# The order of scores, weighing of values and row maxima within an attention turn, in a four-layer transformer kernel

**Profile.** One profiled execution on the slowest core, in us unless ns is written; L12 is line 12 of the kernel. 1 busy time (PEld: TensorE's weight loads), 2 busy tenths in 40 slices (PEclk: granted clock), 3 DMA queues, 4 the chain that ended last, 5 costly groups with the idle time before them and its releaser, 6 DMA issues.

```text
span 1045.8 us, 14792 instructions; the slowest of 8 cores (1034.1 to 1045.8 us)
## 1 busy us (share of the span) xinstructions
PE 898.3 (86%) x5883; PEld 559.3 (53%) x5883; DVE 654.6 (63%) x1075; ACT 492.1 (47%) x894; POOL 207.4 (20%) x210
## 2 busy tenths in 40 slices
PE   1846999999887997899999988999689889948977
PEld 1633333333256885533333327888578778836436
DVE  4524799999157484699999708466253664726923
ACT  1311468777734232347877773461125153212753
POOL 2025800000002030580000000001388000305800
PEclk9976999999998998899999999999758999977988
DMA  6256200000050014630000005300622410143200
GB/s 168 62 152 158 72 1 2 3 1 1 2 147 35 1 34 112 163 100 3 2 1 2 1 1 160 42 1 22 138 66 59 119 35 2 50 105 93 59 2 12
DMA packets 21968, 57.14 MB, mean 55 GB/s; under 512 B 4854, under 2 KB 10116, under 8 KB 21899
## 3 DMA queue, kind: packets, MB, share of 16 engines
q1 hardware_dynamic: 16747, 40.76, 15.8%
q0 software_dynamic: 5152, 15.44, 5.5%
HBM read 32.96 MB, written 0.34 MB: 32 GB/s over the span
## 4 chain that ended last, share of the span: by engine, by line
PE 67%; DVE 14%; DMA 8%; SPq 6%; ACT 3%; issue 2%; DVEq 0%; ACTq 0%
PE ps L1333 15%; PE ps L1576 13%; PE ps L1561 11%; PE ps L1531 8%; DVE maxima L1177 4%; SPq L604 4%; PE ps L1669 3%; PE ps L1671 3%; PE ps L1670 3%; DMA k_stack<-low 2%; PE ps L1319 2%; ACT prob L930 2%; DMA q_stack<-neg_parts 2%; PE ps L1447 2%; DMA c_k<-stage 1%
## 5 line engine op out<-in xcount | busy, mean ns | idle before, releaser
L1177 DVE TENSOR_REDUCE maxima<-ps 128x2 f32<-128x1024 f32 x288 | 341.1, 1221 | 95.3 <-PE ps L1531 91.7
L930 ACT ACTIVATE prob<-ps 128x512 f32<-128x512 f32 x576 | 303.1, 601 | 148.9 <-PE ps L1561 146.3
L1576 PE MATMUL ps<-prob,V 128*32 128x512 f32 (+1 forms) x1280 | 175.6, 565 | 0.8 <-ACT prob L930 0.5
L1561 PE MATMUL ps<-q_stack,k_stack 56*128 56x512 f32 x512 | 151.0, 475 | 18.7 <-ACT prob L930 10.4
L1561 PEld LDWEIGHTS ps<-q_stack,k_stack 56*128 56x128 f32 x512 | 66.2, 185 | 149.5 <-ACT prob L930 111.4
L1531 PE MATMUL ps<-k_stack,q_stack 54*128 54x512 f32 x608 | 119.5, 451 | 22.5 <-DMA k_stack<-low 17.5
L1531 PEld LDWEIGHTS ps<-k_stack,q_stack 54*128 54x128 f32 x608 | 57.8, 191 | 65.8 <-DVE maxima L1177 30.5
L949 ACT ACTIVATE hid<-ps 128x512 f32<-128x512 f32 (+1 forms) x63 | 35.7, 567 | 88.9 <-PE ps L1333 77.2
L1669 PE MATMUL ps<-w_hi,hid_hi 128*128 128x288 f32 x234 | 71.3, 305 | 0.0
L1670 PE MATMUL ps<-w_hi,hid_lo 128*128 128x288 f32 x234 | 69.0, 295 | 0.0
L1671 PE MATMUL ps<-w_lo,hid_hi 128*128 128x288 f32 x234 | 69.0, 295 | 0.0
(11 more groups left out here) (168 smaller groups left out, 1481.9 us busy)
## 6 DMA issues: line engine op xcount, KB each, us to landing
ada_tile<-ada_w SPq DMA_DIRECT2D x3, 1944.0 KB
raw<-w_fc POOLq DMA_DIRECT2D x12, 432.0 KB, 4.2
raw<-w_fc POOLq DMA_DIRECT2D x12, 384.0 KB, 5.4
raw<-w_qkv SPq DMA_DIRECT2D x8, 432.0 KB, 11.0
q_stack<-high SPq DMA_DIRECT2D x24, 144.0 KB
k_stack<-high SPq DMA_DIRECT2D x24, 144.0 KB
mods<-mods_scratch SPq DMA_DIRECT2D x3, 864.0 KB, 4.3
raw<-w_fc_x POOLq DMA_DIRECT2D x8, 220.5 KB, 4.0
```

The source lines that it names most:

```text
L930: nc.scalar.activation(prob[:, turn % 2, k], ps[:, u % 3], ACT.Exp, scale=ATTN_SCALE).then_inc(exp_done, 1)
L1177: nc.vector.reduce_max(dst, ps[:, bank:bank + 2], AX_X).then_inc(aux_free, 1)
L1561: ins = nc.tensor.matmul(ps[:, u % 3, j * width:(j + 1) * width], k_of(head, SROWS, slice(kc * P, (kc + 1) * P)), q_of(l, head, SROWS, col ...
L1576: ins = nc.tensor.matmul(ps[TILE_HEADS * j:TILE_HEADS * (j + 1), 7, 0:width], V[:, kc, head * VW:head * VW + TILE_HEADS], prob[:, turn % 2 ...
```

**Timings so far.**

| what | value |
|---|---|
| time, median of 3 runs | 1056.65 us (1045.87 to 1061.3) |
| the profiled execution's own time | 1047.59 us |
| its span, slowest core | 1045.8 us |
| PE, busy share of the span | 86% |
| DVE | 63% |
| ACT | 47% |
| POOL | 20% |
| mean granted TensorE clock, slowest core | 0.930 |

**Reference program.**

```python
# x: (2, 1024, 288), H = 16 heads of 18
h = modulate(layernorm(x), shift_msa, scale_msa)
scores = einsum('blhd,bmhd->bhlm', q * scale, k)
attn = softmax(scores, axis=-1)
o = einsum('bhlm,bmhd->blhd', attn, v)
x = x + gate_msa * (o @ W_proj + b_proj)
h = modulate(layernorm(x), shift_mlp, scale_mlp)
x = x + gate_mlp * (gelu(h @ W_fc1 + b_fc1) @ W_fc2 + b_fc2)
```

**Modification.** In turns with four units the order on TensorE was: scores 0 and 1, the maxima of this turn, scores 2 and 3, weighing of the turn before, other auxiliary items. It becomes: scores 0, 1 and 2, weighing of the turn before, score 3, maxima, other auxiliary items. Turns with two units keep their order. No instruction is added or taken away in turns with four units, and the waits inside the three functions stay as they are. ("times" repeats the matmuls of a maximum in turns with two units only.)

```diff
                         times = 2 if n < GH // UNIT_PARTS[l] and len(items) > 1 else 1
-                        scores(turn, (0, 1))
-                        for item in row_groups:
-                            auxiliary(item, times)
                         if n == 4:
-                            scores(turn, (2, 3))
-                        if turn > 0:
+                            for k in range(3):
+                                scores(turn, (k,))
                             weigh_values(turn - 1)
+                            scores(turn, (3,))
+                            for item in row_groups:
+                                auxiliary(item, times)
+                        else:
+                            scores(turn, (0, 1))
+                            for item in row_groups:
+                                auxiliary(item, times)
+                            if turn > 0:
+                                weigh_values(turn - 1)
                         for item in items[len(row_groups):]:
                             auxiliary(item, times)
```

**Effect.** Run time went up by 2.7%.

| | before | after |
|---|---|---|
| time, median | 1058.97 us (4 runs) | 1080.28 us (4 runs, 1077.14 to 1088.68) |
| ratio to before | | 1.0273, 95% interval 1.0213 to 1.0333 |
| profiled execution's own time, span | 1047.59 us, 1045.8 us | 1081.77 us, 1080.0 us |
| span and granted clock of core 4 | 1034.1 us, 0.937 | 1060.4 us, 0.934 |
| DVE idle ahead of the maxima | 95.3 us | 126.9 us |

The account below looks back on a forecast made before the run. VectorE's idle time, about 20 us, was taken to cap the gain, with a 2.6 us loop setting steady turns. +22 us less some 5 us, written as +15 on 1056.65 us, led to a forecast of 1070 us, range 1045 to 1089.

Parts of the forecast that it names:

- Turns with an item: Split or output turns, 22 in layers 0 and 1: TensorE waits behind the maxima, 1 us of VectorE idle each, +22 us.
- The steady loop: Plain full turns: the new order breaks the loop through score 0 but makes another through the last exponential, again 2.6 us.
- Gain in steady turns: Steady full turns of layers 0 and 1: at most 0.05 us gained a turn, some 5 us in all.
- The sum: Whole kernel: +22 us from third items less some 5 us from steady turns, written as +15 us on 1056.65 us.

**Why the prediction was right, and what its sum left out.**

**Main cause.** In the traces TensorE's matmuls run in the order in which the program gives them, and one that waits holds up those behind it. The new order puts the third item of a turn (the transposes of maxima or of an output) right behind the two matmul groups for the maxima, and the item needs the PSUM bank of the first of them. TensorE therefore waits 0.97 us for a 1.22 us reduction on VectorE, with the next scores and the next weighing behind it. This wait of the item's matmuls isn't in the trace before; after, it stands at every output and every split of the passes with maxima (4.9 us for five of each, in a stretch of 120 us). Turns with an item grew from 3.22 to 4.29 us and from 2.81 to 3.91 us, and there are 22 of them: 24 us. With nothing changed but the item's place, moved behind the maxima in the old order, the same wait came up, the turns took 4.07 and 3.69 us, and the kernel took 1070.83 us, 1.4% over the kernel before. Among cores whose clock was little disturbed (a mean of 0.93 or more) that is 18 of the 21 us that the whole change costs.

**The steady loop: right on the structure.** The prediction said that the new order breaks the loop through score 0, the first exponential, score 3 and the weighing, and makes one of the same parts through the last exponential. Plain turns take 2.61 us before and after. With the fourth unit's exponential cut to half its width in the new order, turns without maxima took 2.39 us, so that loop does set them. For the old order the loop was read from the trace and not tested.

**Gain in steady turns: forecast at up to 0.05 us a turn, 5 us in all; there was none.** VectorE has a little idle time in each turn that looks like something to win, but the loop through ScalarE and TensorE closes at the same 2.61 us. With that loop shortened by 0.22 us, turns with maxima came down by only 0.04 us on average, to 2.57 us, so the side of the maxima was nearly as tight.

**Turns with an item: forecast 1 us each in 22 turns; measured 1.07 to 1.10 us.** This was the term that decided, and it was right in place, number and size: TensorE's wait for the first maximum, with all that stands behind it.

**The sum: too low by about 14 us.** The prediction took 5 us of gain from 22 us of loss, wrote 15 and forecast 1070 us, 13 us over the 1056.65 us measured at first. The ratio puts the loss at 29 us, so the forecast had less than half of it. Its range of 1045 to 1089 us was wide enough to hold the result. It gave slower by over 2% a chance of 0.38 and within 2% one of 0.57; 2.7% slower is the less likely of the two. Some 5 us are the gain that did not come, and 2 us the rest between 17 and 15; with 22 turns at their measured cost, less what the last pass gives back, this gives 23 us.

The remainder goes with TensorE's clock on the slowest core, for which the sum had no term. Cores that had a granted clock of 0.93 or more in their run had a median span of 1062.4 us after and 1041.2 us before (the latter over 13 executions taken beside the experiments): +21 us, near what the items explain. The slowest core of a run had a median span of 1078.5 us, against 1050.4: +28 us. These slowest cores had mean clocks of 0.890 to 0.925 after and 0.908 to 0.932 before. Two things are seen in the traces. The first stands in the changed turns: on five of eight cores after, and on none before, TensorE's clock fell to about half behind a wait at an item, and the plain turn that followed took 3.81 instead of 2.61 us, 4.8 us in all on the core that had most. In the one trace with only the item moved in the old order, the same wait brought no such turn in these passes, so the wait alone does not explain it. The second stands outside them, in the stages behind the attention of layers 0 and 1. In the profiled execution after, core 1 ran the stretch from 350 to 400 us at 0.81 and core 2 of the same die at 1.00 (first row core 1, second core 2; the column behind POOL is the granted clock):

```profile
350.00:400.00 50.00, 50.00 (x271) 44.74 (x271) 29.27 (x64) 15.77 (x25) 8.62 (x10) 0.81 0.06 17
```

```profile
350.00:400.00 50.00, 49.24 (x280) 42.17 (x278) 33.54 (x84) 18.30 (x29) 9.14 (x11) 1.00 0.10 27
```

The two cores ended at 1079.9 and 1062.2 us. 0.81 is neither the full 2.4 GHz nor the 0.50 of 1.2 GHz that other stretches show. The Trainium skill, "TensorE: Matmul & The Clock Gate", section "Seeing it yourself", describes a current limiter at 13/16, 81.2% of the clock, that takes a whole die once three of its cores run dense matmuls. The trace agrees with the level, not with the reach: two cores of this die had 0.81 and two had 1.00. That the new order brings on more of such stretches is not shown: there are four executions after, the stretches seen lie outside the changed turns, and in one execution of the kernel before, of 1074.97 us, two neighbouring cores also had mean clocks of only 0.879 and 0.887. About 7 us of the 28 stay open between the two.

**Which half of the change does it.** With only score 3 moved behind the weighing and the maxima left where they stood, the kernel took 1058.25 us, 0.5% over the kernel before, plain turns 2.61 us. So parting scores 2 and 3 by the weighing costs 0.5% (0.1 to 0.9%), seen only in turns with an item, which took 3.65 and 3.05 us without a wait for a maximum; the rest of the loss comes with the maxima's move to the end of the turn, next to the item.

**What fell on the way.** The theory that the loss would vanish once the item no longer stood behind its own turn's maxima was too simple. Held back to the next turn behind score 3, the item no longer waited for a maximum, but its result, sent by DMA to the first scores of the next pass, came late, and the kernel took 1100.06 us, with a wait of 2.07 us in the last pass of layer 0 and the clock at 0.50 behind it on its slowest core. Held back only to just ahead of the weighing it took 1069.99 us: by the ratio nearly half of the loss was back, but in a pass only 0.7 of 2.1 us, with 0.36 us of the wait left and 0.64 us more in the turn that waits for the DMA. Of the places tried, the old order's is the only one where the item waited for no maximum, its result was in time, and only its own time was added (0.61 and 0.20 us to the turn).

**What to carry to other kernels.**

When work moves within a loop on an engine that takes it in order, follow not only the moved pieces but also the rare item that stood behind them: ask which buffer it needs, when that comes free, and what used to cover the time. Write out the loop that sets the period in the old and in the new order; if both are made of the same parts, the plain turn will not change, and only the rare turns will. Count those turns, cost each by the wait plus the item's own time, and leave room above the sum for the slowest core's clock.

**Hardware behaviour that was not expected.**

- With the item held back behind score 3, the granted clock fell to 0.50 (1.2 GHz) in the last pass of layer 0, right behind a wait of TensorE of 2.07 us. On core 0 it stayed there to the end of the pass, with TensorE's records at 9.48 of 10 us busy and turns of 4.07 us instead of 2.61; on core 2 of the same execution, after the same wait, turns were back at 2.61 us after two.
- In the kernel after, eleven turns on five cores ran at about half the clock (0.52 from 488.4 to 491.4 us on core 4) behind a wait of some 0.97 us, and took 3.81 us; most turns behind such a wait kept to 2.61 us.
- On one die in one execution, two cores ran at a granted clock of 0.81 from 340 to 410 us, and again from 670 to 760 us, while the other two ran at 1.00 from 340 to 410 us; the first two ended 11 to 18 us later.
